# Graph layer and expert network: layers 1 and 2 of all experts in a first part, layer 3 in a second, and one gated mixing matrix per batch element

**Profile.** How to read it: one execution, slowest core, us unless ns; L and a number is a source line. 1 busy time by engine, 2 the same in 40 slices (tenths; PEclk the granted TensorE clock), 3 DMA queues, 4 the chain that set the end, 5 groups by cost and what they waited for, 6 DMA issues and landing times.

```text
span 2410.6 us, 31769 instructions
## 1 busy us (share of the span) xinstructions
PE 2353.6 (98%) x10329; PEld 1892.5 (79%) x10329; DVE 1735.4 (72%) x2878; ACT 1042.7 (43%) x1567; POOL 656.3 (27%) x476
## 2 busy tenths in 40 slices
PE   4899999999999999999999999999999999999998
PEld 2677777777777777888888888888888888888887
DVE  5666566666656655688878878878878878878876
ACT  2566666666666664433233233233233332332332
POOL 4666666666666651000000000000001000000000
PEclk7999999999999999999999999999999999999999
DMA  4343333343433332012222222222222222222221
GB/s 132 118 153 140 144 148 139 136 152 148 153 143 137 133 131 88 9 53 86 72 70 88 70 74 84 70 75 84 70 77 81 70 79 80 70 79 79 70 70 44
DMA packets 95489, 235.31 MB, mean 98 GB/s; under 512 B 8154, under 2 KB 48258, under 8 KB 95362
## 3 DMA queue, kind: packets, MB, share of 16 engines
q1 hardware_dynamic: 94066, 232.98, 27.4%
q10 hardware_dynamic: 1296, 0.66, 0.1%
HBM read 120.36 MB, written 113.25 MB: 97 GB/s over the span
## 4 chain that ended last, share of the span: by engine, by line
PE 94%; DMA 1%; ACT 1%; issue 0%; SPq 0%; DVE 0%; DVEq 0%; ACTq 0%
PE bank L1053 29%; PE bank L1055 29%; PE bank L1060 29%; PE bank L1042 4%; DMA x_in<-x_scratch 1%; PE bank L1029 1%; PE bank L1138 1%; PE bank L1045 1%; PE bank L1043 1%; ACT z L585 0%; SPq L316 0%; ACT t_ring L645 0%; PE bank L1162 0%; PE bank L1180 0%; DVE x_in L930 0%
## 5 line engine op out<-in xcount | busy, mean ns | idle before, releaser
L585 ACT ACTIVATE z<-bank,bn_shift,bn_scale 128x512 f32<-128x512 f32 x904 | 698.8, 779 | 1022.2 <-PE bank L1060 1022.1
L1053 PE MATMUL bank<-h1h,w_hi 128*128 128x512 f32 x1024 | 411.1, 402 | 1.5 <-ACT z L585 1.5
L851 DVE CAST h1h<-z 128x1024 fp32r<-128x1024 f32 x196 | 135.8, 693 | 383.4 <-PE bank L1060 379.8
L1053 PE MATMUL bank<-xh,w_hi 128*128 128x512 f32 x1024 | 400.2, 391 | 6.5 <-ACT z L585 4.7
L1055 PE MATMUL bank<-h1h,w_lo 128*128 128x512 f32 x1024 | 400.5, 391 | 0.0
L1055 PE MATMUL bank<-xh,w_lo 128*128 128x512 f32 x1024 | 399.4, 390 | 0.0
L1060 PE MATMUL bank<-xl,w_hi 128*128 128x512 f32 x1024 | 317.5, 391 | 5.3 <-DVE xl L843 5.3
L1060 PE MATMUL bank<-h1l,w_hi 128*128 128x512 f32 x1024 | 315.6, 389 | 0.0
L540 POOL TENSOR_TENSOR x_def<-x_def,bo_mix 128x1024 f32<-128x1024 f32 x15 | 41.1, 2742 | 816.8 <-DMA x_def<-x_scratch 816.8
L1053 PEld LDWEIGHTS bank<-xh,w_hi 128*128 128x128 f32 x1024 | 192.7, 188 | 49.1 <-issue 5.6
L1060 PEld LDWEIGHTS bank<-xl,w_hi 128*128 128x128 f32 x1024 | 192.9, 189 | 45.9 <-DVE xl L843 5.7
(11 more groups left out here) (113 smaller groups left out, 3713.6 us busy)
## 6 DMA issues: line engine op xcount, KB each, us to landing
z_scratch<-z SPq DMA_DIRECT2D x120, 512.0 KB, 2.7
z2d<-z_scratch SPq DMA_DIRECT2D x120, 512.0 KB, 3.3
x_in<-x_scratch SPq DMA_DIRECT2D x49, 512.0 KB, 4.2
x_ring<-in_x_dram SPq DMA_DIRECT2D x32, 512.0 KB, 4.3
x_scratch<-x_ring SPq DMA_DIRECT2D x32, 512.0 KB, 3.4
x_scratch<-t_ring SPq DMA_DIRECT2D x32, 512.0 KB, 2.9
out_dram<-x_in SPq DMA_DIRECT2D x17, 512.0 KB, 6.1
x_def<-x_scratch SPq DMA_DIRECT2D x15, 512.0 KB, 5.5
```

Of the source, the lines that this page charges most:

```text
L585: return nc.scalar.activation(z, bank[:, b, :], ACT.Relu, bias=bn_shift[:, layer, i:i + 1], scale=bn_scale[:, layer, i:i + 1])
L851: nc.vector.tensor_copy(h1h[:, par], z[:]).then_inc(s_h1h, 1)
L1053: nc.tensor.matmul(dst, w_at(w_hi, n, e, c, h), hi[:, rows], start=(first and c == 0), stop=False)
```

**Timings so far.**

| what | value |
|---|---|
| median of 3 runs | 2411.75 us (2411.54 to 2412.42) |
| profiled execution, its time | 2412.44 us |
| span of its profile | 2410.6 us |
| PE (TensorE matmul) busy | 2353.6 us, 98% |
| DVE (VectorE) busy | 1735.4 us, 72% |
| ACT (ScalarE) busy | 1042.7 us, 43% |
| POOL (GpSimd) busy | 656.3 us, 27% |
| chain that ended last | PE 94%, of it the layer products (L1053, L1055, L1060) 29% each |
| DMA | 235.31 MB, mean 98 GB/s; 145 GB/s at a busy share of 0.39 from 300 to 600 us |
| transposes | four of 128x128 (L1138) start 0.36 us before the next product starts |
| sigmoid of the gates (L654) | 0.20 us |
| start | first layer 1 product at 63.4 us; granted clock 0.72 of full from 0 to 60 us |

**Task.**

```python
h = layernorm(x)                                                   # b, n, d
msg_in   = (einsum('mn,bnd->bmd', origin * adj, h) + edge_bias)       * sigmoid(h @ gate_weight + bias_gate)
msg_out  = (einsum('mn,bnd->bmd', origin.T * adj, h) + out_edge_bias) * sigmoid(h @ out_gate_weight + out_bias_gate)
msg_loop = h * sigmoid(h @ loop_gate)
x = x + relu(msg_in + msg_out + msg_loop)                          # "x1"
x2 = layernorm(x)
w = softmax(mean(x2, axis=0) @ Wr + br)                            # n, e
h1 = relu(bn1(einsum('bfd,edh->bfeh', x2, W1) + b1))
h2 = relu(bn2(einsum('bfeh,ehk->bfek', h1, W2) + b2))
y  = einsum('bfeh,ehd->bfed', h2, Wo) + bo
return x + einsum('bfed,fe->bfd', y, w)
```

**Modification.** The spill covers all 256 units: the first part now has 33 slots, each with the graph work of tile s and layers 1 and 2 of all 8 units of tile s-1. The second part is layer 3 alone, 32 tiles of 8 units, each unit loaded from DRAM into a ring of four, weighted by VectorE, rounded to its high part by ScalarE, and its low part made by VectorE. In the graph work, ScalarE and VectorE build for each batch element one matrix (in matrix * in gate + out matrix * out gate + identity * loop gate); TensorE transposes it and makes one float32 product of 256 columns with it. The gated edge biases are written into the PSUM banks ahead of the product. x2 no longer goes through DRAM. The low parts of layer 1's results are made by VectorE, where GpSimd made those of the first part.

```diff
+            def mix_in(s, par):                      # ScalarE
+                act.wait_ge(s_gate, s + 1)
...
+                for q in range(Q):
+                    ins = nc.scalar.activation(mix[:, q * P:(q + 1) * P], in_mat[:], ACT.Copy,
+                                               scale=gates[:, par, q, 0:1])
+                ins.then_inc(s_mix1, 1)
...
+            def slot(s, par):                        # ScalarE
+                u0 = (s - 1) * E
+                for u in range(E):
+                    if u == 0 and some(s, NQ):
+                        seed_in(s, par)
...
+                    if some(u0 + u):
+                        relu1(u0 + u, u)
+                    if u == 0 and some(s, NQ):
+                        copy_mixT(s)
...
+                    if some(u0 + u - 2):
+                        relu2(u0 + u - 2, (u - 2) % E)
+                    if u in (2, 3) and some(s + 1, NQ):
+                        norm1(s + 1, 1 - par, u - 2)
+                    if u == 4 and some(s, NQ):
+                        norm2(s, par)
+                    if u == 7 and some(s + 1, NQ):
+                        sigmoid(s + 1, 1 - par)
+                        mix_in(s + 1, 1 - par)
...
+            def mix_out(s, par):                     # VectorE, at the end of slot u == 7
+                dve.wait_ge(s_mix1, s + 1)
+                for q in range(Q):
+                    m = mix[:, q * P:(q + 1) * P]
+                    ins = nc.vector.scalar_tensor_tensor(m, out_mat[:], gates[:, par, q, 1:2], m, ALU.mult, ALU.add)
+                ins.then_inc(s_mix2, 1)
+            def mix_loop(s, par):                    # VectorE, the same with ident and gate 2
+                dve.wait_ge(s_mix2, s + 1)
...
-            def messages(s, j, p):
-                if p == 0:
-                    pe.wait_ge(s_h, s + 1)
-                if some(s * 2 + p - 1):
-                    pe.wait_ge(s_t1, s * 2 + p)
-                    pe.wait_ge(s_t2, s * 2 + p)
-                moving = h_ring[:, j % 2, 2 * p:2 * p + 2, :]
-                for i, matT in enumerate((in_matT, out_matT)):
-                    dst = bank[:, 4 + i, :].rearrange("p (q d) -> p q d", q=2)
-                    nc.tensor.matmul(dst, matT[:], moving, start=True, stop=False)
-                    nc.tensor.matmul(dst, ident_r[:], edge_hi[:, i:i + 1, :].to_broadcast([P, 2, D]),
-                                     start=False, stop=False)
-                    ins = nc.tensor.matmul(dst, ident_r[:], edge_lo[:, i:i + 1, :].to_broadcast([P, 2, D]),
-                                           start=False, stop=True)
+            def mix_transposes(s):
+                pe.wait_ge(s_mix3, s + 1)
+                if some(s - 1):
+                    pe.wait_ge(s_xl, s * KC)
+                for q in range(Q):
+                    ins = nc.tensor.transpose(bank[:, 6, q * P:(q + 1) * P], mix[:, q * P:(q + 1) * P], ident[:])
+                ins.then_inc(s_mixT_ps, 1)
+            def messages(s, par):
+                pe.wait_ge(s_mixT, s + 1)
+                pe.wait_ge(s_seed2, s + 1)
+                for q in range(Q):
+                    ins = nc.tensor.matmul(out_ps[:, q], mixT[:, q * P:(q + 1) * P], h_ring[:, par, q, :],
+                                           start=False, stop=True, skip_group_check=True)
...
+            def slot(s, par):                        # TensorE
+                u0 = (s - 1) * E
+                for u in range(E):
+                    if some(u0 + u):
+                        layer1(s - 1, 1 - par, u, u0 + u)
+                    if u == 0 and some(s, NQ):
+                        mix_transposes(s)
+                    if u == 1 and some(s, NQ):
+                        messages(s, par)
...
+                    if u == 5 and some(s, NQ):
...
+                        x_transposes(s, 0)           # waits for norm2(s)
+                        x_transposes(s, 1)
...
+                    if some(u0 + u - 2):
+                        layer2(u0 + u - 2, (u - 2) % E)
...
+            def tile(d, par):                        # ScalarE, second part
                 for e in range(E):
...
+                    act.wait_ge(s_zw, d * E + (e + 1))
+                    if some(d * E + (e - 2)):
+                        act.wait_ge(s_l3, d * E + (e - 1))
+                    nc.scalar.activation(h2h[:, e % 2, :], z2d[:, e % ZRING, :], ACT.Copy).then_inc(s_h2h, 1)
+                    if e == 0 and some(d - 1):
+                        copy_yT(d - 1, 1 - par)
...
+            def tile(d, par):                        # VectorE, second part
                 for e in range(E):
+                    n = d * E + e
+                    if some(n + 1, NU):
+                        weigh(n + 1, (e + 1) % E)    # z2d *= w_bcast, 128x1024
+                    split_lo(n, e)                   # h2l = z2d - h2h, 128x1024, waits s_h2h
+                    if e == 4 and some(d - 1):
+                        output(d - 1, 1 - par)       # x1_in += PSUM, 128x1024
...
+            def tile(d, par):                        # TensorE, second part
                 for e in range(E):
+                    layer3(d * E + e, d, par, e)
+                    if e == 1 and some(d - 1):
+                        y_transposes(d - 1, 1 - par)
```

More of the change, by code:

```diff
@@ L102, in adj_ffn_kernel @@
         bo_mix = sb("bo_mix", [P, D])
-        xh = [sb(f"xh{i}", [P, HW], F32R) for i in range(2)]
-        xl = [sb(f"xl{i}", [P, HW], F32R) for i in range(2)]
-        z1 = sb("z1", [P, HW])
+        xh1 = sb("xh1", [P, HW], F32R)
+        xl1 = sb("xl1", [P, HW], F32R)
+        z1 = sb("z1", [P, 2, HW])
         h1h = sb("h1h", [P, 2, HW], F32R)
@@ L183, in adj_ffn_kernel @@
         s_bn = sem("bn_dve_step")
-        s_x = [sem(f"x_loaded{i}") for i in range(RING)]
+        s_x = [sem(f"x_loaded{i}") for i in range(2)]
         s_w = [sem(f"w_loaded{i}") for i in range(WRING)]
@@ L226, in adj_ffn_kernel @@
         s_zst = [sem(f"z2_stored{i}") for i in range(2)]
-        s_z2w = sem("layer2_weighted")
+        s_soft = sem("softmax_dve_step")
+        s_featT = sem("feat_transposed")
+        s_logit = sem("logits_ready")
+        s_expo = sem("expo_ready")
+        s_wT = sem("w_transposed")
+        s_bomix = sem("bo_mix_psum_ready")
+        s_bc = sem("w_broadcast_psum_ready")
+        s_wb = [sem(f"w_broadcast_ready{i}") for i in range(2)]
+        s_bo = sem("bo_mix_ready")
+        s_zd = [sem(f"z2_loaded{i}") for i in range(ZRING)]
+        s_zw = sem("z2_weighted")
         s_h2h = sem("h2_hi_ready")
@@ L253, in some, with at, out_tiles, half_count @@
             return not isinstance(n, int) or (0 <= n and (top is None or n < top))
+        def at(s, *which):
+            return isinstance(s, int) and s in which
         def slots(eng, slot):
[L257 to L282, removed]
+            for s in (-1, 0, 1):
+                slot(s, s % 2)
+            with eng.Fori(1, NQ // 2 - 1) as k:
+                slot(k * 2, 0)
+                slot(k * 2 + 1, 1)
+            for s in (NQ - 2, NQ - 1, NQ):
+                slot(s, s % 2)
+        def out_tiles(eng, tile):
+            tile(0, 0)
+            tile(1, 1)
+            with eng.Fori(1, NQ // 2 - 1) as g:
+                tile(g * 2, 0)
+                tile(g * 2 + 1, 1)
+            tile(NQ - 2, 0)
+            tile(NQ - 1, 1)
+        def half_count(n, par):
+            return (n - par) * 8 + 16
         def w_at(t, layer, e, c, h):
@@ L440, in _ @@
-            full_tiles(sp, tile)
-            sp.wait_ge(s_outd, NS * 2)
-            store(x1_def, NS - 1, s_outdst)
-            sp.wait_ge(s_out, NF * 2)
-            store(x1_in[1], NQ - 1, s_outst[1])
-            sp.wait_ge(s_outst[0], NF // 2 * 16)
-            sp.wait_ge(s_outst[1], (NF + 1) // 2 * 16)
-            sp.wait_ge(s_outdst, NS * 16)
+            def slot(s, par):
+                u0 = (s - 1) * E
+                for u in range(E):
+                    if some(u0 + u - 2):
+                        spill(u0 + u - 2, u % 2)
+                    if u == 3 and some(s, NQ):
+                        store_x1(s, par)
+                    if u == 6 and some(s, NQ) and some(s + 2, NQ):
+                        sp.wait_ge(s_x1st, s * 16 + 16)
+                        sp.wait_ge(s_x2, s + 1)
+                        load_x(s + 2, par)
+                    for m in weights_due(W_LOAD, s, u):
+                        load_w(m)
+                    if u == 6 and at(s, NQ):
+                        sp.wait_ge(s_x1st, NQ * 16)
+                        sp.wait_ge(s_acc, NQ + 1)
+                        sp.wait_ge(s_xT, NQ * KC)
+                        sp.wait_ge(s_zst[0], NQ * 16)
+                        sp.wait_ge(s_zst[1], NQ * 16)
+                        for n in range(ZRING - 1):
+                            load_z2(n, n)
@@ L450, in _ @@
+            out_tiles(sp, tile)
+            store(NQ - 1, 1)
+            sp.wait_ge(s_outst[0], NQ // 2 * 16)
```

(205 more changed lines are left out.)

818 lines of the change are left out of this document (253 added, 565 removed).

**Effect.** New time over old: 1.0131, so slower.

The changed kernel took 2443.35 us (median of 4 runs, 2442.46 to 2444.67) against 2411.64 us before (4 runs): ratio 1.0131, 95% interval 1.0114 to 1.0149. It is slower by 1.3%. The forecast was faster, 2,388 us, with a range up to 2,425 us.

A forecast was written before the change was run, and what follows sets the result against it. TensorE was taken to bound the kernel. Bottom up, start 62, first part 31 x 49.3 + 44, hand-over 5, second part 32 x 22.7 and end 10 gave 2,376 us; from before, 2,413; it took 2,388, range 2,350 to 2,425.

The forecast's parts named there:

- The saving on messages: First part, per tile: messages at 5.3 us become products of 1.8 us plus transposes of 0.4, saving 3.1 us, 100 in all.
- The wait for the mixing matrix: First part, each slot: TensorE idles 2.4 us before the transposes while ScalarE and VectorE build the matrix, 75 us in all.
- The list of what the change adds: First part, each slot: a mixing matrix wait of 2.4 us and a norm2 cost of 0.5 us, 75 and 16 us.
- 22.6 us a tile and 10 us of allowance: Second part: 96 matmuls and eight transposes a tile on TensorE, which still bounds it, with 10 us allowed for little slack.
- VectorE's sum of 21.1 us: Second part, per tile: VectorE needs 8 x (1.255 + 1.226) + 1.2 us, below TensorE's 22.6 us.
- The wait for norm2: First part: norm2 sits behind a relu of layer 2 and costs 0.5 us a slot, 16 us in all.
- The start: Before the steady slots: stays near 60 us and gives back perhaps 5 us.
- the serial chain of the start: At the start: this chain remains, so the start stays near 60 us.
- The two sums of the forecast: Whole kernel: bottom up 2,376 us; from the time before 2,413 us; the gap put down to earlier small stalls possibly not surviving.
- The strongest way to slower: Second part: VectorE's operations and waits come to 24 us a tile, TensorE follows, about 2,430 us; slower overall had chance 0.20.

**Why the prediction was wrong.**

The main cause of the slower time is that TensorE waits in every slot of the first part for small ScalarE and VectorE work that feeds the new message product, because that work stands behind other work in the engines' in-order queues. Moving three pieces of it a few places earlier in those queues, with no operation added or left out, took the kernel from 2443.4 to 2324.9 us, 118 us. Without these moves the waits, and the half clock that came with them, use up what the cheaper messages save.

- **The saving on messages was right.** Forecast was 3.1 us a tile, 100 us in all. The trace shows 0.40 us of transposes and 1.62 us of products where 5.3 us were, 3.3 us a tile, 105 us.
- **The wait for the mixing matrix was right in kind and near in size.** Forecast was 2.4 us a slot, 75 us; measured were 2.00 us a slot, 58 us without the first tile. The chain of relu, sigmoid, gated copies and VectorE operations ran as forecast, at 4.7 us from 602.82 to 607.50; the forecast's own terms, with 0.2 us of latency, add up to 4.9 us and not to the 5.1 us that it gives, so 0.2 us of its 2.4 are a slip.
- **A second wait was missed; this is the step that failed, the largest of several.** The list of what the change adds had only the mixing matrix and norm2. It did not ask when the gated edge bias is seeded into PSUM. VectorE does that (1.66 us) after its split of unit 0, and that split ended only 0.7 us before TensorE was ready for the message product. The wait was 0.99 us a slot, 29.7 us. With the seed alone put ahead of the split the wait was gone and the kernel took 2407.3 us, 36 us less (27 to 50 us by single runs, which spread from 2393.2 to 2416.0 us with their granted clock).
- **The granted clock was taken as full.** After the start the kernel before kept it at full. In the changed kernel it stood at half for nine intervals of 3.4 us in the first part, 15 us. With ScalarE's part of the mixing matrix put earlier, TensorE's longest waits for it fell from 2.0 to 1.6 us and the intervals were gone (2416.1 us, of 27 us saved 10 are the wait). In the kernel with the earlier seed, which kept the 2.0 us waits, eight stayed. The Trainium skill, on the page "TensorE: Matmul & The Clock Gate", section "A second HAM failure mode: psum-queue depth-cycling", tells of another kernel in which short idle times between groups of matmuls made the clock swing between its two levels. The rows here agree in kind, with PE idle for 83.7 of 1440 us in waits of at most 2.0 us.
- **The second part was mis-sized, not by VectorE's load but by GpSimd.** Forecast was 22.6 us a tile and 10 us of allowance; measured were 23.36 us, 24 us over 32 tiles. VectorE's sum of 21.1 us had room. But once a tile GpSimd's 2.9 us addition held one of VectorE's operations, which otherwise takes 1.22 us, to 3.36 us, and TensorE waited for the low parts, 28.7 us in all before the loads of its weights. With that addition cut to 4 columns (which leaves the output bias out nearly everywhere) the tile took 22.67 us and the kernel 22 us less. The trace of the kernel before had 30 VectorE operations held in this way; the forecast took its VectorE times from means of groups with few or none of them. The Trainium skill, on the page "SBUF — State Buffer", section "SBUF: two separate sides", says that a VectorE operation with two SBUF inputs and a GpSimd operation that reads SBUF exclude each other for a whole instruction at a shared port pair. The trace agrees: in the tile shown VectorE's operation ends 1.08 us after GpSimd's, which is about the time that it takes alone.
- **The wait for norm2, the second layer norm, was over-estimated**, 0.5 us a slot forecast, about 0.25 us seen. **The start was under-estimated as a gain:** the first layer 1 product starts at 39.6 us instead of 63.4 us, though by then the kernel before had done two tiles' messages (10.6 us at full clock), so 13 us net where 5 were forecast. The forecast held that the serial chain of the start remains. It did not: the kernel before let TensorE wait 19.9 us there for x_in from DRAM, and the changed kernel does not send x2 through DRAM.
- **The two sums of the forecast disagreed, and that was a sign.** One, built bottom up, gave 2,376 us; the other, from the time before, 2,413 us. The forecast took a point between, 25 us under the second, with no row behind it; that is nearly half of the 55 us by which it was off. The bottom-up one was low because its slot of 49.3 us counts only the waits that were found. The measured slot is 50.97 us, from the transposes of tile 1 at 49.75 us to those of tile 31 at 1578.87 us: 1.7 us more, 52 us over 31 slots, with the message wait 1.0, the clock 0.5, and slower products, such as 2.86 us for the twelve from 607.90 us instead of 2.72.
- **The strongest way to slower that was named did not happen as such.** It put the loss on VectorE's load in the second part, 24 us a tile. The loss was mainly in the first part.

The account against 2,411.6 us: messages -105, start -13, mixing wait +58, message wait +30, clock +15, norm2 +7, second part +24 over its bound, gives 2,428 us; measured 2,443.4 us. The 16 us left are in part slower layer products, which do not come from the waits: with all three pieces moved and no wait before it, a group of twelve still took 2.94 us behind the message product and the next group 2.80 us, where the kernel before took 2.73 us behind its messages. What slows them, and how much it costs over all slots, is not shown.

What stays open is why the granted clock falls in one kernel and not in another with nearly the same idle time. The idle time in all does not decide it: between 120 and 1,560 us TensorE was idle for 75.1 us without a fall when ScalarE's part of the mixing matrix alone was put earlier, and for 58.8 us with falls when the seed alone was. Only the coincidence with the longest single waits, 1.6 us against 2.0 us, was seen.

**What to carry to other kernels.**

When an edit hangs small operations of other engines in front of the bottleneck engine's work, write down for each of them which instruction stands ahead of it in its in-order queue and what that one waits for. Here one product had two such feeders, and two engines had to be reordered before the first wait went: moving ScalarE's part alone gave 10 of 58 us of waiting back, moving VectorE's too gave the rest. If two ways to sum the same forecast differ by more than its expected gain, 37 us against 24 us here, terms are missing in it, and a point between the two sums is no estimate. And where a mean of a group is used as the price of one operation, look in the timeline for single operations that take much longer.

**What the runs showed that was not expected.**

- The half clock intervals of 3.4 us appear in a kernel that is 94% busy on TensorE. In ten runs of one kernel, the one with the seed alone moved, the time followed the mean granted clock from 2393.2 us at 0.991 to 2416.0 us at 0.980, so they can make a kernel's own time uneven by 1%.
- GpSimd's addition of 2.9 us, done once a tile by an engine that is busy for 13% of the span, cost 22 us through one VectorE operation per tile.
- DMA at 224 GB/s and a share of 0.68 for 700 us delayed VectorE by only 2.1 us in all. With GpSimd's addition cut to 4 columns TensorE was busy for all of these 700 us, so there the loads of the spilled units cost it nothing.
